# Masked key copies moved from VectorE to POOL, with a new order of calls, in a three-part transformer layer on 8 cores

### Which function is being tuned?

```python
x = x + _L0_attn_ref(_layernorm(x), ...)        # a gated linear recurrence (scan over 64 steps), 16 heads of 16
x = x + _L0_xattn_ref(_layernorm(x), ctx, ctx)  # cross attention on the context
x = x + _L0_ffn_ref(_layernorm(x), ...)         # 8 experts of 176, 2 chosen, and a shared one of 352

# the recurrence
bterm = input_gate * k * v
_, mem = jax.lax.associative_scan(scan_op, (aterm, bterm), axis=1)
mem_n = _group_norm(mem, mn_w, mn_b, N_HEADS, EPS_GN)
out = _group_norm(mem_n * q, gn_w, gn_b, N_HEADS, EPS_GN)
out = out * output_gate @ Wo.T

# the cross attention: 8 key heads, 4 query heads to each, head width 8
scores = jnp.einsum('bkgsd,bktd->bkgst', qh, kh) * scale
attn = jax.nn.softmax(scores, axis=-1)
out = jnp.einsum('bkgst,bktd->bkgsd', attn, vh)

# the experts
wmat = (jax.nn.one_hot(topk_i, N_EXPERTS) * topk_w[..., None]).sum(axis=1)
e = jnp.einsum('ntf,nhf->nth', jax.nn.silu(g) * u, down_w)
```

### What does the change do?

`mask_keys` is made by POOL with the same operands and the same waits. It stands in POOL's list behind the first block's decay (block 0) and behind the first block's norm of the cross attention (block 1). POOL's `open_gate(1)` moves behind `norm3_rstd(0, 1)`. Three products of the zero tile are left out: `keep_clock(1)`, one `warm_queries(1, 1)` (a second one remains) and one `warm_gate(1, 1)`; others change places. The lists of ScalarE, TensorE and VectorE are ordered anew, with the same calls in them.

```diff
--- before.py
+++ after.py
@@ -419,6 +419,13 @@
                 pool.wait_ge(*og_tanh.at(i, KC))
                 pool.tensor_scalar(th_og[i], th_og[i], 1.0, SN, ALU.add, ALU.mult).then_inc(og_open.sem, 1)
 
+            def mask_keys(i):
+                pool.wait_ge(kmask_ready, 1)
+                pool.wait_ge(*kt_kept.at(i, 1))
+                pool.tensor_tensor(kb[i][:, :, :, :], kt[i][:, :, :].unsqueeze(2).broadcast_to([P, NB, KVH, SEQ]),
+                                  kmask[:, :, :].unsqueeze(1).broadcast_to([P, NB, KVH, SEQ]),
+                                  ALU.mult).then_inc(k_masked.sem, 1)
+
             def weigh(i, k):
 
                 pool.wait_ge(*(silu_done if apart(i, k) else up_done).at(i, k + 1))
@@ -458,39 +465,41 @@
             norm1_rstd(1, 0)
             norm1_rstd(1, 1)
             decay(0)
+            mask_keys(0)
             decay(1)
             open_gate(0)
             norm2_rstd(0, 0)
             norm2_rstd(0, 1)
-            open_gate(1)
+            mask_keys(1)
             norm3_rstd(0, 0)
             norm3_rstd(0, 1)
+            open_gate(1)
             norm2_rstd(1, 0)
             hidden_low(0, 0)
             hidden_low(0, 1)
             norm2_rstd(1, 1)
             hidden_low(0, 2)
             weigh(0, 3)
...
@@ -718,165 +727,165 @@
             widen_consts()
             keep_x(0, 0)
             keep_x(0, 1)
+            halve_biases()
             first_tap(0, 0)
+            first_tap(0, 1)
+            spread_decay()
+            keys_values(0)
             widen_mask()
-            first_tap(0, 1)
             conv_activation(0, 0)
-            keep_queries(0)
             conv_activation(0, 1)
             query_squares(0)
+            keep_x(1, 0)
             first_tap(1, 0)
-            keep_x(1, 0)
+            keep_queries(0)
+            first_tap(1, 1)
             key_squares(0)
-            first_tap(1, 1)
             keep_x(1, 1)
-            spread_decay()
-            halve_biases()
+            router_high()
             input_gate(0, 0)
             input_gate(0, 1)
-            keys_values(0)
             weight_high(0)
             decay_gate(0, 0)
             decay_gate(0, 1)
             widen_keys(0)
+            conv_activation(1, 0)
+            weight_high(1)
+            query_squares(1)
             keys_values(1)
+            keep_queries(1)
             keys_transposed(0)
-            weight_high(1)
-            conv_activation(1, 0)
-            router_high()
             conv_activation(1, 1)
             key_squares(1)
-            query_squares(1)
             mem_squares(0)
-            keep_mem(0, 0)
-            keep_queries(1)
-            keep_mem(0, 1)
+            weight_high(2)
             input_gate(1, 0)
             input_gate(1, 1)
-            weight_high(2)
             weight_high(3)
+            keep_mem(0, 0)
+            keep_mem(0, 1)
             widen_mem(0)
+            keys_again(0)
+            decay_gate(1, 0)
             out_squares(0)
+            decay_gate(1, 1)
             keep_out(0, 0)
+            widen_keys(1)
             keep_out(0, 1)
-            decay_gate(1, 0)
-            decay_gate(1, 1)
-            weight_high(4)
-            weight_high(5)
             widen_out(0)
             output_gate(0, 0)
             output_gate(0, 1)
-            widen_keys(1)
-            weight_high(6)
             keys_transposed(1)
-            weight_high(7)
-            weight_high(8)
...
@@ -1241,9 +1250,8 @@
             project_gamma(0)
             project_q(1)
             spread_keys(0)
-            keep_clock(1)
+            project_k(1)
             turn_keys(0)
-            project_k(1)
             center_mem(0)
             project_ig(1)
             sum_mem(0)
@@ -1253,27 +1261,27 @@
             project_v(1)
             center_out(0)
             sum_out(0)
-            warm_out(0, 1)
             project_og(0)
             turn_keys(1)
+            warm_out(0, 1)
             spread_out(0)
-            warm_queries(0, 1)
+            warm_scan(1, 1)
             warm_keys(1, 1)
             spread_keys(1)
             warm_queries(0, 1)
             project_out(0)
-            warm_scan(1, 1)
             center_mem(1)
+            warm_gate(0, 1)
             sum_mem(1)
+            warm_queries(0, 1)
             turn_queries(0, 0)
-            warm_gate(0, 1)
+            warm_mem(1, 1)
+            warm_mem(1, 1)
             warm_gate(0, 1)
             scores_by_row(0, 0)
+            warm_mem(1, 1)
             warm_product(1, 1)
-            warm_mem(1, 1)
-            warm_mem(1, 1)
             turn_queries(0, 1)
-            warm_mem(1, 1)
             scores_by_row(0, 1)
             project_og(1)
             turn_maxima(0, 0)
@@ -1282,8 +1290,8 @@
             scores_by_column(0, 1)
             scores_by_row(0, 3)
             scores_by_column(0, 2)
+            spread_mem(1)
             scores_by_column(0, 3)
-            spread_mem(1)
             turn_maxima(0, 1)
             values(0, 0)
             scores_by_column(0, 4)
@@ -1297,18 +1305,16 @@
             center_out(1)
             turn_values(0, 1)
             sum_out(1)
+            warm_h(0, 1)
             warm_queries(1, 1)
-            warm_queries(1, 1)
-            warm_out(1, 1)
             warm_h(0, 1)
             warm_h(0, 1)
             warm_h(0, 1)
-            warm_h(0, 1)
+            warm_out(1, 1)
+            warm_gate(1, 1)
             turn_h(0)
-            warm_gate(1, 1)
-            warm_gate(1, 1)
+            gate_up(0, 0)
             spread_out(1)
-            gate_up(0, 0)
             router_logits(0)
             gate_up(0, 1)
             project_out(1)
@@ -1319,80 +1325,80 @@
             down(0, 1)
             scores_by_row(1, 0)
             gate_up(0, 4)
-            down(0, 2)
+            gate_up(0, 5)
             scores_by_row(1, 1)
             turn_queries(1, 1)
-            gate_up(0, 5)
+            gate_up(0, 6)
+            turn_maxima(1, 0)
             scores_by_row(1, 2)
-            turn_maxima(1, 0)
-            gate_up(0, 6)
+            gate_up(0, 7)
             scores_by_column(1, 0)
             scores_by_column(1, 1)
             scores_by_row(1, 3)
             scores_by_column(1, 2)
             scores_by_column(1, 3)
-            gate_up(0, 7)
+            down(0, 2)
             turn_maxima(1, 1)
             values(1, 0)
             scores_by_column(1, 4)
             scores_by_column(1, 5)
             values(1, 1)
             scores_by_column(1, 6)
+            scores_by_column(1, 7)
             turn_weights(0)
-            scores_by_column(1, 7)
             gate_up(0, 8)
             turn_values(1, 0)
             values(1, 2)
             values(1, 3)
+            gate_up(0, 9)
             down(0, 3)
+            turn_values(1, 1)
             down(0, 4)
-            turn_values(1, 1)
-            gate_up(0, 9)
             down(0, 5)
-            down(0, 6)
             gate_up(0, 10)
             gate_up(0, 11)
+            down(0, 6)
+            gate_up(0, 12)
+            turn_h(1)
             down(0, 7)
-            gate_up(0, 12)
+            gate_up(0, 13)
+            router_logits(1)
             down(0, 8)
-            turn_h(1)
-            gate_up(0, 13)
             gate_up(1, 0)
+            down(0, 9)
             gate_up(1, 1)
-            router_logits(1)
-            down(0, 9)
+            up(1, 8)
             down(0, 10)
+            down(0, 11)
             gate_up(1, 2)
-            gate_up(1, 3)
-            down(0, 11)
-            gate_up(1, 4)
-            gate_up(1, 5)
-            turn_weights(1)
             down(0, 12)
             down(0, 13)
+            gate_up(1, 3)
+            gate_up(1, 4)
             down(1, 0)
+            turn_weights(1)
+            gate_up(1, 5)
...
@@ -1597,13 +1603,6 @@
                 dve.wait_ge(*k_high.at(i, 1))
                 dve.scalar_tensor_tensor(k2[i][:, :, CTX:2 * CTX], ctxs[i][0:SEQ, :, :], SK, k2[i][:, :, 0:CTX], ALU.mult,
                                          ALU.subtract).then_inc(k_low.sem, 1)
-
-            def mask_keys(i):
-                dve.wait_ge(kmask_ready, 1)
-                dve.wait_ge(*kt_kept.at(i, 1))
-                dve.tensor_tensor(kb[i][:, :, :, :], kt[i][:, :, :].unsqueeze(2).broadcast_to([P, NB, KVH, SEQ]),
-                                  kmask[:, :, :].unsqueeze(1).broadcast_to([P, NB, KVH, SEQ]),
-                                  ALU.mult).then_inc(k_masked.sem, 1)
 
             def queries_low(i, t):
                 dve.wait_ge(*q_high.at(i, t + 1))
@@ -1780,47 +1779,47 @@
             norm1_apply(0, 0)
             norm1_apply(0, 1)
             convolve(0, 0, 1)
+            norm1_stats(1, 0)
+            convolve(0, 1, 1)
+            norm1_moments(1, 0)
             convolve(0, 0, 2)
-            convolve(0, 0, 3)
-            norm1_stats(1, 0)
-            norm1_moments(1, 0)
             norm1_stats(1, 1)
```

(231 more changed lines are left out.)

32 lines of the change are left out of this document (13 added, 19 removed).

### What did one profiled run look like?

The page is one execution under the profiler, slowest core; times in us unless marked ns, Lnnn a source line. Parts: engine busy times, 40 slices in busy tenths (PEclk is TensorE's granted clock), DMA queues, the critical chain, the costliest instruction groups (busy, mean ns, idle before and its releaser), DMA issues.

```text
span 146.6 us, 2983 instructions; the slowest of 8 cores (145.7 to 146.6 us)
## 1 busy us (share of the span) xinstructions
PE 129.6 (88%) x985; PEld 99.7 (68%) x985; DVE 112.6 (77%) x302; ACT 79.2 (54%) x175; POOL 42.6 (29%) x82
## 2 busy tenths in 40 slices
PE   0289999998888899998999999999999969999990
PEld 0168897896745455454787776677889758888880
DVE  0557579989989887999998999966677995236892
ACT  3161988971898268882434296954444424153420
POOL 6404001000112200006007100199871752885000
PEclk9999999999999879999999999999999999999998
DMA  3999999700000000000000000000000000000102
GB/s 122 205 283 286 363 335 340 267 26 0 0 0 0 0 4 0 0 4 0 0 2 0 0 4 0 0 7 0 4 2 0 2 0 8 32 0 0 40 0 72
DMA packets 3678, 8.83 MB, mean 60 GB/s; under 512 B 560, under 2 KB 2224, under 8 KB 3664
## 3 DMA queue, kind: packets, MB, share of 16 engines
q1 hardware_dynamic: 3376, 8.41, 18.3%
q10 hardware_dynamic: 288, 0.23, 0.5%
HBM read 8.12 MB, written 0.52 MB: 59 GB/s over the span
## 4 chain that ended last, share of the span: by engine, by line
PE 72%; DVE 14%; issue 4%; ACT 3%; DMA 2%; POOL 2%; DVEq 0%; POOLq 0%; ACTq 0%
PE bank_b L889 9%; PE bank_a L889 9%; PE bank_c L1214 7%; PE bank_b L923 5%; PE bank_a L923 4%; PE bank_d L923 4%; PE bank_d L1214 3%; PE bank_b L1062 3%; PE bank_b L1115 3%; PE bank_c L977 3%; PE bank_c L923 2%; PE bank_a L960 2%; DMA x_in<-in_x 2%; PE bank_a L1115 2%; PE bank_d L960 2%
## 5 line engine op out<-in xcount | busy, mean ns | idle before, releaser
L439 POOL TENSOR_TENSOR work<-work 128x256 f16<-128x256 f32 x23 | 16.0, 706 | 12.4 <-ACT work L712 12.2
L1214 PE MATMUL bank_c<-wfd_h,work 128*128 128x256 f16 x84 | 17.1, 273 | 0.0
L432 POOL TENSOR_TENSOR work<-work 128x256 f32<-128x256 f32 x17 | 12.7, 760 | 13.7 <-ACT work L696 13.2
L712 ACT ACTIVATE work<-work 128x256 f16<-128x256 f32 x27 | 11.0, 414 | 10.0 <-PE bank_d L1214 4.7
L705 ACT ACTIVATE work<-bank_b 128x256 f32<-128x256 f32 x14 | 5.4, 383 | 14.6 <-PE bank_b L889 14.6
L889 PE MATMUL bank_b<-work,wfg_h 128*128 128x256 f16 x56 | 10.7, 273 | 1.6 <-DVE work L1730 1.6
L889 PE MATMUL bank_a<-work,wfg_h 128*128 128x256 f16 x56 | 10.7, 272 | 0.2 <-DVE work L1730 0.2
L889 PE MATMUL bank_b<-work,wfu_h 128*128 128x256 f16 x56 | 10.7, 272 | 0.1
L889 PE MATMUL bank_a<-work,wfu_h 128*128 128x256 f16 x56 | 10.7, 273 | 0.0
L1719 DVE SCALAR_TENSOR_TENSOR work<-work,bank_a 128x256 f32<-128x256 f32 x14 | 5.8, 415 | 5.4 <-ACT work L705 5.4
L705 ACT ACTIVATE work<-bank_a 128x256 f32<-128x256 f32 x14 | 5.3, 381 | 8.3 <-PE bank_a L889 8.2
(11 more groups left out here) (211 smaller groups left out, 376.4 us busy)
## 6 DMA issues: line engine op xcount, KB each, us to landing
stage<-in_wfg SPq DMA_DIRECT2D x2, 896.0 KB, 13.0
stage<-in_wfu SPq DMA_DIRECT2D x2, 896.0 KB, 14.8
stage<-in_wfd SPq DMA_DIRECT2D x2, 896.0 KB, 15.0
wqkv<-in_wqkv SPq DMA_DIRECT2D x2, 256.0 KB, 5.5
out_y<-x SPq DMA_DIRECT2D x4, 128.0 KB, 2.2
x_in<-in_x SPq DMA_DIRECT2D x3, 128.0 KB, 5.8
wgate<-in_wgate SPq DMA_DIRECT2D x1, 272.0 KB, 7.2
wqkv<-in_wqkv SPq DMA_DIRECT2D x2, 128.0 KB, 4.5
```

The lines of the kernel that those rows point to most:

```text
L432: pool.tensor_tensor(ff_w[k % 2][i], src, wx[i], ALU.mult).then_inc(weighted.sem, 1)
L439: pool.tensor_tensor(hid_l[k % 2][i], hidden(i, k), hid_h[k % 2][i], ALU.subtract).then_inc(hid_low.sem, 1)
L712: act.activation(hid_h[k % 2][i], hidden(i, k), ACT.Copy).then_inc(hid_high.sem, 1)
L1214: ins = pe.matmul(down_columns(i, t), h[k % 2][i][:, tile(t)], w[:, k, :], start=first and (t == 0 or i == BLOCKS - 1), stop=last, skip_gr ...
```

### What were the times without the change?

| | before |
|---|---|
| median of 2 runs | 148.33 us (148.13 to 148.52) |
| profiled execution | 148.35 us |
| its span, slowest core (others 145.7 to 146.4 us) | 146.6 us |
| TensorE (PE) busy | 129.6 us (88%) |
| VectorE (DVE) busy | 112.6 us (77%) |
| ScalarE (ACT) busy | 79.2 us (54%) |
| GpSimd (POOL) busy | 42.6 us (29%) |
| PE, DVE busy of 10 us, 30 to 40 us | 9.03, 9.43 us |
| PE, DVE busy of 10 us, 40 to 50 us | 8.19, 8.83 us |
| PE, DVE busy of 10 us, 110 to 120 us | 8.44, 8.81 us |
| chain that ended last, by engine | PE 72%, DVE 14%, issue 4%, ACT 3%, DMA 2%, POOL 2% |

### Faster or slower?

Change in run time: +9.9%.

| | before | after |
|---|---|---|
| median, undisturbed runs beside each other | 148.3 us | about 163 us |
| ratio after / before | | 1.0985 (95% interval 1.0944 to 1.1025) |
| profiled execution | 148.35 us | 163.43 us |
| its spans, all 8 cores | 145.7 to 146.6 us | 158.1 to 161.6 us |
| VectorE busy, slowest core | 112.6 us | 118.2 us |

The kernel became slower by 9.85%, some 14.6 us. VectorE is busy for longer although it does 2.4 us less work, and TensorE is busy for longer although three products are gone.

The account below looks back on a forecast made before the run. From 8 us on, TensorE and the dependent VectorE steps around it were taken to set the end. The sum was 148.3 + 3 (first copy) + 4 (second copy) - 1.7 (gains) = 153.6 us, range 148.5 to 157.5.

Parts of the forecast that it names:

- price of TensorE's two waits: Beside the two mask copies, late VectorE steps delay TensorE: 3 us at the first copy, about 4 us at the second.
- VectorE steps with SBUF inputs are held until POOL's instruction is over: Beside each mask copy on POOL, a VectorE step reading SBUF waits for that POOL instruction to end.
- the two 0.6 to 0.8 us cases of the old trace: Beside POOL's decay a 32-column square took 0.60 us (0.19 alone); beside a POOL multiply the norm's apply took 0.80 (0.41 alone).
- A copy takes 5.5 us on POOL: Each mask copy of 2048 columns: eight f32 multiplies of 256 columns at 760 ns, estimated at 5.5 us per copy.
- The first copy costs 3 us: From about 27.5 to 33 us the memory's root chain waits 3 us, delaying second centering, out root and mixer.
- The second copy costs 4 us: Behind the norm's root, the apply and second block's root chain wait up to 5.5 us; about 4 reach TensorE.
- The rest of the change gains 1.7 us: Gains: 1 us from VectorE's relief, 0.2 us for one idle product in a busy stretch, 0.5 us from routing's wait.
- the wait of the routing: TensorE's wait at the routing, which the new order was to fill with gate products: a gain of 0.5 us.

### Why the direction was right and the size was missed

The main cause of the measured 9.85% is that each of POOL's two mask copies, one instruction of 4.06 us, holds a VectorE instruction with SBUF inputs for as long as it lasts (4.00 and 3.91 us for steps that take 0.40 and 0.19 us), TensorE waits 3.05 and 2.67 us for that instruction or for the one behind it, and TensorE's granted clock falls from 1.00 to 0.50 in the first wait or just behind it and stays low for some 7 to 14 us, from core to core, and for a shorter while behind the second. With both copies given back to VectorE, and the new order kept, the spans were 147.2 to 150.3 us (median 147.9) against 158.1 to 161.6 us (median 160.9) with the change; with only the copies moved, in the old order, 156.9 to 160.2 us.

The prediction said 153.6 us, range 148.5 to 157.5; measured was about 163 us. The step that failed is its price of TensorE's two waits, 3 and 4 us, each taken as time lost once, with nothing for the low clock that follows: that clock took 5 to 7 us. Beside it the new order, put down as a gain, lost about 2 us. Step by step:

- *VectorE steps with SBUF inputs are held until POOL's instruction is over.* Right, and the two 0.6 to 0.8 us cases of the old trace were enough to see it. With each copy cut into eight instructions of 256 columns the same SiLU took 0.62 us in place of 4.00, and the kernel's spans fell to 152.0 to 154.9 us, although each copy now took longer (7.20 us for the first). The Trainium skill, "SBUF — State Buffer", section "Who interferes with whom", states that a GpSimd instruction that reads SBUF and a VectorE instruction with two SBUF inputs, or one such as `tensor_scalar` in a mode with two ports, exclude each other for a whole instruction, by whoever issues first. The traces agree for both kinds (the SiLU's product of two inputs 4.00 us, the norm's `tensor_scalar` 4.13 us with only the copies moved), and in both directions: a copy that began just behind VectorE's scan took 4.96 us in place of 4.06.
- *A copy takes 5.5 us on POOL.* It took 4.06 us. The size was taken from an f32 multiply of 256 columns, times eight; a 16-bit piece of 256 columns takes 0.67 us, and eight of them 5.3 us, so a part of each instruction's time doesn't grow with its length. This miss worked the other way: the holds were shorter than foreseen.
- *The first copy costs 3 us.* This was the largest miss. It costs 6.8 us, the difference of the median spans with and without the first copy on POOL, the second being there in both. It was not the memory's root chain that met the copy but the second block's SiLU, which feeds TensorE directly. The wait itself was well sized: from the centering of the first block's memory to that of its output the kernel took 9.99 us with the copies back on VectorE, 12.59 us with the copies on POOL and the wait filled with idle products on a core whose clock stayed at 1.00, so the hold costs 2.6 us. With the change that stretch took 15.89 to 18.87 us. The other 3.3 to 6.3 us are the clock, which the prediction left out: on the slowest core TensorE was busy 0.95 us of the 4 us around the wait, the clock went to 0.50, and from 32 to 44 us all of TensorE's work, without a break, ran at half speed (the decay's product took 3.76 us in place of 1.97).
- *The second copy costs 4 us.* It costs 6.2 us by itself (154.1 against 147.9 us). The hold is again near the forecast: from the first block's mixer product to its first scores by column it was 11.56 us with both copies on VectorE, 15.14 us with them on POOL and the waits filled, 3.6 us more; with the change 16.06 to 17.14 us, so that 0.9 to 2.0 us are the clock.
- *How much is the clock.* By these two stretches the holds cost 6.2 us and the low clock 5.1 to 7.4 us, from core to core. By the median spans, filling both waits with 14 and 12 idle products took 160.9 to 155.9 us, 5.0 us less, with VectorE held as long as with the change (4.01 and 3.92 us); on two of those four cores the clock was 1.00 till 70 us, on the other two it fell all the same, later, with TensorE busy in every stretch ahead of it. The Trainium skill, "TensorE: Matmul & The Clock Gate", section "Part 1: The HAM clock gate (the "warmup" mystery)", has TensorE's clock at half rate when it has been idle and at full rate when busy. The trace with the change agrees on the fall, which came in or just behind a wait. It differs on the way back, where TensorE was busy from 32 to 44 us at a clock of 0.50, and so does the fall on those two filled cores, which came without an idle stretch; there the measurement decides. What decides when the clock falls and how long it stays low stays open.
- *The rest of the change gains 1.7 us.* The term had three parts: 1 us for a relieved VectorE, 0.2 us for an idle product, 0.5 us for the wait of the routing. The last two were to be a gain of 0.7 us; the new order with those products left out, and both copies on VectorE, lost 1.8 us in spans (147.9 against 146.1 us). The wait of the routing grew from 1.6 to 1.9 us, and TensorE's waits for the vector engines in the last part of the kernel from 2.1 to 4.4 us. Which call of the new order costs it wasn't tried alone. The relief of VectorE wasn't measured by itself: it is contained in the costs of the copies, and what can be seen of it is that the last part, behind the turning of the first block's hidden rows, took 79.4 to 79.5 us with the change and 80.0 to 80.1 us on three of four cores with both copies on VectorE.

The median spans add up by construction: 146.1 + 1.8 + 6.2 + 6.8 = 160.9. They come from one profiled execution of each kernel, with 4 to 8 cores that differ by up to 3.5 us. Over the undisturbed cores of all executions (20 to 100 of each kernel) the medians are 145.7 us before, 148.4 with the new order alone, 153.7 with the second copy on POOL, 159.6 with both, and 155.3 with both and the waits filled: 2.7 us for the order, 5.3 for the second copy, 5.9 for the first, and 4.3 us back for the filled waits. The three terms of the forecast, 3, 4 and -1.7 us, all erred to the same side.

### What carries over to other kernels?

Before work goes from VectorE to POOL, compare the length of one POOL instruction with the slack of every VectorE step that can fall beside it, not POOL's idle time with the length of the work: here POOL was idle 71% of the time and 2.4 us taken off VectorE cost 11 to 13 us. Where such a move is wanted all the same, cut it into short instructions (here 5 to 6.5 us back, and still some 6 us above both copies on VectorE). Untried here, but suggested by the traces: put it beside VectorE work that reads PSUM (row maxima took 0.68 us beside POOL's pieces as without them), and don't start it right behind a signal that also releases VectorE. And when a change makes TensorE wait for some 3 us, look at the granted clock behind the wait before pricing it: filling two waits with idle products gave 4 to 5 us back with nothing else changed.

### What did the runs show of the hardware?

- A held VectorE instruction ended less than 0.3 us behind POOL's, whatever its own size: 32 columns 3.91 us, 256 columns 4.00 and 4.13 us. What stands behind it in VectorE's list waits as well, also work that reads only PSUM: with the change the row maxima of the first block started at 63.36 us, though their scores were done at about 59.7.
- Between POOL pieces of 0.67 us most VectorE steps of 32 columns took 0.54 to 0.65 us in place of 0.19, and POOL's pieces were stretched too (up to 1.65 us, beside VectorE's split of 1024 columns, 1.68 us in place of 1.22).
- The low clock differs from core to core in one execution of the same program. With the change the first one lasted about 7 us on cores 0 and 7 and 10 to 14 us on the others, with TensorE busy all the time once its wait was over, and the stretch from the memory's centering to the output's took 15.89 us on core 0 and 18.81 us on core 3, with the same instruction held. With the waits filled two cores of four had no low clock there (12.59 us); on the other two it fell to 0.5 from about 34 to 38 us (14.27 us). What decides this on a core stays open.
